# The last node tile of a graph layer in another order, and its normalised rows added by ScalarE

## The chip, the cores and the metric

The kernel runs on one core of a Trainium2 chip. The metric is the device time of one execution in microseconds (us); a run reports the time of the core from launch to end, and the median over the runs is compared.

## The reference

The input x has 625 rows (nodes) of 1024 numbers, with 20,000 edges in two relations. One graph layer and one expert layer follow each other, all in fp32:

```python
x = x + gnn(layernorm(x), edges)         # gnn(h) = h + elu(rgcn(t5norm(h))) @ wo
x = x + ffn(layernorm(x))

# rgcn:  out = n @ W_root + bias          (F = 286 columns)
#        for r in 0, 1:  out += segment_mean over edges of relation r of (n[src] @ W_rel[r])
# ffn:   shared = mean over 2 of  gelu(x @ sW1 + sb1) @ sW2 + sb2      (hidden 256)
#        gates  = x @ rW + rb;  top 2 of 8 experts, softmax of the two
#        moe    = sum of the two experts' gelu(x @ W1 + b1) @ W2 + b2, weighted
```

After the graph layer a row is therefore y = x + layernorm(x) + elu(...) @ wo, and its layer norm (called x3 below) is the input of the gates, the shared experts and the routed experts.

## The kernel before, in words

The 625 rows are T = 5 tiles of 128 rows (the last has 113). Matmuls that need fp32 accuracy are made of a high and a low part of each operand, three products for one (`hilo`, L1277, whose matmuls have line L1283). The high part is made by ScalarE as a rounding copy, the low part by VectorE as a difference, so each operand passes ScalarE, then VectorE, then TensorE.

Each engine has its own instruction stream, written out by hand and executed in order; engines wait for each other with counting semaphores. There is no planner: the order of the work is the order of the code. The stages are these.

1. **Group loop** (to about 86 us). The adjacency counts are built from 40 groups of 500 edges: VectorE compares (L958), TensorE counts (L1359), VectorE adds (L968). Between the groups TensorE projects the tiles with the relation weights. ScalarE scales the projections out of PSUM (`h_out`, L711, one per tile), and afterwards splits the router weights (L735) and the output weights (`unit_hi`, L688; VectorE's part is `unit_lo`, L497).
2. **Graph tiles** (86 to about 152 us), a loop over s. TensorE aggregates tile s: `aggregate(s, r, ...)` (L1394) multiplies the counts of relation r with the projections, relation 1 in two column halves. It adds the root product, transposes the ELU of tile s-1 (`elu_t`, L1403) and multiplies it with wo (`output`, L1409, matmuls L1283 and L1419). VectorE computes the ELU (L1060 to L1079, with ScalarE's exponential at L779), makes the low parts of the transposed ELU (L1043, L1045, behind ScalarE's L765, L766), adds the output to `y_acc` (L1086) and takes the row sums (`stats`, L885, L887). GpSimd turns the sums to scales (`row_scale`, L577 to L581), ScalarE writes the normalised rows x3 (`rows_out`, L754), SyncE stores them to DRAM (L421), TensorE transposes them (`rows_t`, L1293), ScalarE and VectorE split them (`split_rows` L676, `split_rows_lo` L893).
3. Before `y_acc` gets an output, it must hold x + layernorm(x). Five GpSimd instructions do this, one per tile (L594, semaphore `s_xh`), after GpSimd has cleared `late` (L590), which waits for the end of the counts.
4. **Gates and shared experts** (142 to about 194 us). `up_half(e, m, a)` is 24 matmuls: shared expert e, hidden half m, node half a. `gates(a)` (L1427) is 16. The shared weights sW1 are loaded by SyncE (L424) and split by `split_hi(e)` (ScalarE, L745) and `split_lo(e)` (VectorE, L1033). VectorE and TensorE then make the routing tables (L1099 to L1165).
5. **Expert tiles** (187 to 321 us), NT = 17 tiles of 128 routed rows: `tile_rows` transposes gathered rows (L1531), ScalarE copies them (`rows_t_out`, L807, semaphore `r_x`), `tile_up` multiplies with W1 (L1541), VectorE copies the result (`keep_u`, L1231), `tile_hidden` transposes it (L1549), ScalarE applies the GELU, `tile_down` multiplies with W2 (L1283), whose parts are split by `w2_hi` (L837) and `w2_lo` (L1214).
6. **Closing blocks** (321 us to the end): ten blocks of shared down products, to which the gathered expert rows are added.

The order of TensorE around the last graph tile is, before: `up_half(0,0,0)`, `elu_t(4)`, `output(4)`, `rows_t` of tile 3, `up_half(0,1,0)`, `gates(0)`, `rows_t` of tile 4, `gates(1)`, `up_half(0,0,1)`. That of VectorE after the ELU of tile 4: add output 3, stats 3, low parts of ELU tile 4, low parts of rows 3, add output 4, stats 4, low parts of rows 4, `split_lo(1)`. That of ScalarE after the copies of ELU tile 4: rows out 3, split rows 3, rows out 4, split rows 4, `split_hi(1)`.

Of the kernel before, what the change touches and what calls it, by code (L numbers as in the profile page):

```python
# [13 lines left out]
F32 = mybir.dt.float32  # L14
# [4 lines left out]
ALU = mybir.AluOpType  # L19
ACT = mybir.ActivationFunctionType  # L20
# [18 lines left out]
def program(nc, x, src, dst, rel, ln_w, w_rel, w_root, conv_b, wo, rw, rb, w1, b1, w2, b2, sw1, sb1, sw2, sb2, out):  # L39
# [39 lines left out]
    with ctx:  # L79
# [3 lines left out]
        def sem(name):  # L83
            return ctx.enter_context(nc.semaphore(name))
# [209 lines left out]
        s_scale = sem("s_scale")  # L294
        s_xh = sem("s_xh")
        s_n = sem("s_n")
        s_xr = sem("s_xr")
# [19 lines left out]
        s_ylo = sem("s_ylo")  # L317
        s_o = sem("s_o")
        s_x2 = sem("s_xtwo")
        s_x3 = sem("s_xthree")  # L320
# [184 lines left out]
        def _(pool):  # L505
# [63 lines left out]
            pool.wait_ge(s_p, own.n)  # L569
            own.mark(pool.tensor_scalar(nmr[:, :], nmr[:, :], -1.0, None, ALU.mult))  # L570
            pool.wait_ge(s_p, own.n)

# [18 lines left out]

            for t in range(T):
                r = rows[t]
                pool.tensor_scalar(y_acc[0:r, t, :], y_acc[0:r, t, :], rstd_1[0:r, t:t + 1], nmr[0:r, t:t + 1],  # L594
                                   ALU.mult, ALU.add).then_inc(s_xh, 1)
            for t in range(T):
# [69 lines left out]
        def _(act):  # L666
# [38 lines left out]
            def h_out(t):  # L705
# [3 lines left out]
                if t in (0, 3):  # L709
                    act.wait_ge(s_scale, 1 + t // 3)  # L710
                act.activation(h_rel[t][0:rows[t], :, 0:F], ps[h_bank(t)][0:rows[t], :, 0:F], ACT.Copy,  # L711
                               scale=scale[0:rows[t], t:t + 1]).then_inc(s_hs, 1)

            centre(0)
            split_rows(0, 0)
# [14 lines left out]
            h_out(1)  # L730
            split_rows(4, 4)
            for t in range(2, T):
                h_out(t)
            act.wait_ge(s_small, 32)
            act.activation(rw_hl[:, :, 0, :], rw_sb[:, :, :], ACT.Copy).then_inc(s_rw, 1)  # L735
# [21 lines left out]
            for s in range(T + 2):  # L757
                if 2 <= s != T:
                    rows_out(s - 2)
                t = s - 1  # L760
                if 0 <= t < T:
                    act.wait_ge(s_yt, t + 1)
                    if t >= 1:
                        act.wait_ge(s_o, t)
                    act.activation(yt_hl[0][:, :, 0:rows[t]], yt_bank(t)[:, 0:KF, 0:rows[t]], ACT.Copy)  # L765
                    act.activation(yt_tail[0:TAIL, 0:rows[t]], yt_bank(t)[0:TAIL, KF, 0:rows[t]],  # L766
                                   ACT.Copy).then_inc(s_yhi, 1)
                if s == T:
                    rows_out(s - 2)
                t = s - 2  # L770
                if 0 <= t < T:
                    split_rows(t, T + t)
                if s == T - 1:
                    act.wait_ge(s_root, 1)
                    split_hi(0, False)
                if s < T:
                    r = rows[s]
                    act.wait_ge(s_m, s + 1)
                    act.activation(e_sb[0:r, :], m_sb[0:r, :], ACT.Exp).then_inc(s_e, 1)  # L779

            act.wait_ge(s_o, T)
            split_hi(1, False)
            act.wait_ge(s_gt, 1)
# [89 lines left out]
        def _(dve):  # L873
# [160 lines left out]


            dve.wait_ge(s_convb, 16)
            dve.wait_ge(s_scale, 2)
            for s in range(T + 2):
                t = s - 1
                if 0 <= t < T:  # L1040
                    dve.wait_ge(s_yhi, t + 1)
                    r, mids = rows[t], slice(T_GAP, T_GAP + FT)
                    dve.tensor_tensor(yt_hl[1][:, :, 0:r], yt_bank(t)[:, 0:KF, 0:r],  # L1043
                                      yt_hl[0][:, :, 0:r].bitcast(F32), ALU.subtract)
                    dve.tensor_tensor(yt_tail[mids, 0:r], yt_bank(t)[mids, KF, 0:r],  # L1045
                                      yt_tail[mids, 0:r].bitcast(F32), ALU.subtract).then_inc(s_ylo, 1)
                t = s - 2
                if 0 <= t < T:
                    split_rows_lo(t, T + t)
# [31 lines left out]
                t = s - 1  # L1081
                if 0 <= t < T:
                    r = rows[t]
                    dve.wait_ge(s_o, t + 1)
                    dve.wait_ge(s_xh, t + 1)
                    dve.tensor_tensor(y_acc[0:r, t, :], y_acc[0:r, t, :],  # L1086
                                      ps[0][0:r, :, :].rearrange("p a n -> p (a n)"), ALU.add).then_inc(s_x2, 1)
                    stats(t, T + t, s_x2, t + 1)

            split_lo(1, False)  # L1090

# [109 lines left out]
            for q in range(2, 4):  # L1201
                hidden_scale(q)
            for q in range(2, 4):
                hidden_lo(q)

# [26 lines left out]

            keep_u(0)
            w2_lo(0, rings[0])
            tile_lo(0)
# [40 lines left out]
        def _(pe):  # L1276
# [111 lines left out]

            def aggregate(t, r, tiles, start=True, stop=True):

                cols = slice(t * P, t * P + rows[t])
                for at, o in agg_views(t)[1][r]:
                    for s in tiles:
                        ins = pe.matmul(o, a_t[0:rows[s], s, r, cols], h_rel[s][0:rows[s], r, at:at + o.shape[1]],  # L1394
                                        start=start and s == tiles[0], stop=stop and s == tiles[-1])
                return ins
# [10 lines left out]
            def output(t):  # L1407
# [6 lines left out]
                for h in range(2):  # L1414
# [4 lines left out]
                    ins = pe.matmul(ps[0][0:rows[t], h, :], yt_tail[0:TAIL, 0:rows[t]], wo_tail[0:TAIL, cols],  # L1419
                                    start=False, stop=True)  # L1420
                ins.then_inc(s_o, 1)

# [8 lines left out]

            def up_half(e, m, a):

                return hilo(hidden_bank(KH * e + m)[:, a, 0:NL],
                            [((sw1_hl[e][0][:, k, m * P:(m + 1) * P], sw1_hl[e][1][:, k, m * P:(m + 1) * P]),
                              (xt[:, 0, k, a * NL:(a + 1) * NL], xt[:, 1, k, a * NL:(a + 1) * NL]))
                             for k in range(KD)])

            pe.wait_ge(s_lo, 3)
            slot0, slot1 = (2, 3, 4), (0, 1)  # L1440
            for s in range(T - 1):
# [6 lines left out]
                elif s >= 2:  # L1448
                    root(s)
                aggregate(s, 0, slot0 + slot1)  # L1450
                if s >= 1:
                    elu_t(s - 1)
                if s >= 2:
                    rows_t(x3, s_x3, s - 2, T + s - 2)
                aggregate(s, 1, slot0 + slot1).then_inc(s_agg, 1)
                if s >= 1:
# [21 lines left out]
            pe.wait_ge(s_lo, U_SW1 + 1)  # L1478
            up_half(0, 0, 0)
            elu_t(T - 1)  # L1480
            output(T - 1)
            rows_t(x3, s_x3, T - 2, 2 * T - 2)
            up_half(0, 1, 0)
            pe.wait_ge(s_rw, 2)
            pe.wait_ge(s_x2, T)
            gates(0)
            rows_t(x3, s_x3, T - 1, 2 * T - 1)
            pe.wait_ge(s_xlo, 2 * T)
# [78 lines left out]
            pe.wait_ge(s_tab, 1)  # L1567
            ring_next = ring_of(0)
            pe.wait_ge(f_g, 2)
            tile_rows(0)  # L1570
            up_half(1, 1, 1).then_inc(f_h, 1)
            for e in range(2):
# [65 lines left out]
```

## Time and profile before

| | |
|---|---|
| runs | 358.68, 360.81, 360.97 us; median 360.81 |
| profiled execution | 361.2 us, span from first to last instruction 359.5 us |
| TensorE matmuls busy | 323.9 us, 90% of the span |
| VectorE busy | 238.1 us, 66% |
| ScalarE busy | 126.1 us, 35% |
| GpSimd busy | 79.7 us, 22% |
| mean granted TensorE clock | 0.989 |

The profile is of one execution. The page names engines PE (TensorE matmuls), PEld (its weight loads), DVE (VectorE), ACT (ScalarE), POOL (GpSimd) and SP (SyncE). "L1283" is line 1283 of the kernel; for a helper such as `hilo` it is the helper's line, so groups of one line can belong to several callers and are told apart by shapes and by time. A wait is shown before the instruction that ended it, with the engine, tile and line that released it. Matmuls overlap in the pipeline, so a group's duration in the timeline is a little longer than its share of the chain of waits, in which the pieces follow each other without overlap.

### The profile page before, as it was taken

Reading aid. Unit: us, or ns where it says so; the run is one execution under the profiler, and the core shown is the slowest. Engines: PE = TensorE matmul, PEld = TensorE weight load, DVE = VectorE, ACT = ScalarE, POOL = GpSimd, SP = SyncE. Lnnn points to the kernel's source line nnn. Section 1 sums busy time; section 2 is a strip of 40 time slices with the busy share of each in tenths; the row PEclk is TensorE's granted clock in tenths of the full one; section 3 lists DMA queues with packets and bytes.
Section 4 is the critical chain, followed back from the end, with each engine's and each line's share of the span. In section 5 each row is a group of like instructions: output and inputs, shape, how many; then the busy total and the mean of one; then the engine's idle time right before and its main releaser. Section 6 shows DMA issues by size and latency. Waiting matters only on the chain.

```text
span 359.5 us, 5738 instructions
## 1 busy us (share of the span) xinstructions
PE 323.9 (90%) x1904; PEld 278.1 (77%) x1904; DVE 238.1 (66%) x460; ACT 126.1 (35%) x170; POOL 79.7 (22%) x96
## 2 busy tenths in 40 slices
PE   1799998888799999677989799999899999999995
PEld 1699886667688988565988688888788888877873
DVE  2999999996666556443644565846666457563785
ACT  2667110040113313223306557546455456440000
POOL 5734010003610110110021133222342221003730
PEclk9999999999999999998999899999999999999999
DMA  8950050000001136467023149479697994114993
GB/s 254 317 154 3 2 158 1 3 1 13 5 0 58 60 96 208 162 248 255 21 68 110 58 129 334 169 287 357 260 336 245 369 415 147 61 69 152 313 397 116
DMA packets 26754, 57.59 MB, mean 160 GB/s; under 512 B 2702, under 2 KB 16282, under 8 KB 26725
## 3 DMA queue, kind: packets, MB, share of 16 engines
q1 hardware_dynamic: 20198, 33.89, 27.9%
q0 software_dynamic: 3888, 14.16, 11.8%
q10 hardware_dynamic: 2638, 9.17, 6.5%
q8 instruction: 16, 0.26, 0.3%
q14 instruction: 14, 0.11, 0.1%
HBM read 66.25 MB, written 14.03 MB: 223 GB/s over the span
## 4 chain that ended last, share of the span: by engine, by line
PE 66%; DVE 18%; issue 6%; DMA 3%; ACT 3%; DVEq 3%; ACTq 0%; POOL 0%; POOLq 0%
PE ps L1283 33%; PE ps L1541 16%; PE ps L1394 6%; PE ps L1531 4%; DVE work L958 4%; DVE arena_r L924 3%; DVEq L971 2%; DMA sw_raw<-in_src 2%; PE ps L1293 2%; DVE sw_raw L958 1%; DVE st L885 1%; DVE big L968 1%; DMA big<-xrow,tok_i 1%; PE ps L1549 1%; PE ps L1427 1%
## 5 line engine op out<-in xcount | busy, mean ns | idle before, releaser
L1283 PE MATMUL ps<-arena_r 128*128 128x512 f32 (+1 forms) x264 | 67.3, 401 | 2.9 <-DVE arena_r L1045 2.9
L1541 PE MATMUL ps<-big,tile 128*128 x272 | 63.5, 388 | 1.4 <-issue 1.4
L1541 PEld LDWEIGHTS ps<-big,tile 128*128 128x128 f32 x272 | 52.6, 194 | 10.1 <-issue 2.3
L1283 PE MATMUL ps<-arena_r,xt 128*128 128x286 f32 (+1 forms) x360 | 59.6, 309 | 0.6 <-DVE arena_r L924 0.6
L1283 PE MATMUL ps<-xt,arena_r 128*128 128x314 f32 (+2 forms) x312 | 59.1, 343 | 0.2 <-DVE xt L1033 0.2
L1283 PEld LDWEIGHTS ps<-arena_r 128*128 128x128 f32 (+1 forms) x264 | 48.0, 188 | 13.4 <-DVE arena_r L1045 3.1
L606 POOL DMA_INDIRECT big<-xrow,tok_i x17 | 33.4, 1966 | 104.8 <-PE ps L1531 79.2
L1283 PEld LDWEIGHTS ps<-xt,arena_r 128*128 128x128 f32 (+1 forms) x312 | 50.1, 187 | 6.3 <-DVE xt L1033 0.4
L1283 PEld LDWEIGHTS ps<-arena_r,xt 128*128 128x128 f32 (+1 forms) x360 | 50.3, 192 | 1.1 <-issue 0.8
L837 ACT ACTIVATE arena_r<-raw 128x2048 fp32r x17 | 32.5, 1910 | 26.9 <-DMA raw<-in_L_ffn_W 16.3
L1214 DVE TENSOR_TENSOR arena_r<-raw,arena_r 128x2048 fp32r<-128x2048 f32 x17 | 38.9, 2286 | 1.0 <-ACT arena_r L837 1.0
L1231 DVE COPY tile<-ps 128x256 f32<-128x256 f32 x17 | 7.2, 426 | 35.1 <-PE ps L1541 35.1
L1394 PE MATMUL ps<-raw,big 128*128 128x287 f32 (+7 forms) x150 | 26.0, 326 | 0.6 <-DVE far_u L1022 0.6
L807 ACT ACTIVATE tile<-ps 128x1024 f32<-128x1024 f32 x17 | 17.4, 1026 | 24.3 <-PE ps L1531 24.3
L1224 DVE COPY work<-ps 128x1024 f32<-128x1024 f32 x17 | 20.8, 1225 | 7.7 <-PE ps L1283 7.6
L1359 PE MATMUL ps<-work,sw_raw 125*128 125x200 f16 x164 | 21.4, 252 | 5.0 <-DVE big L968 4.3
L1394 PEld LDWEIGHTS ps<-raw,big 128*128 128x128 f32 (+2 forms) x150 | 21.6, 187 | 3.6 <-DVE far_u L1022 0.9
L958 DVE TENSOR_TENSOR work<-late,mid 125x800 f16<-125x800 f16 x40 | 23.4, 586 | 0.0
L1359 PEld LDWEIGHTS ps<-work,sw_raw 125*128 125x128 f16 x164 | 12.7, 97 | 12.0 <-DVE work L958 10.8
L615 POOL DMA_INDIRECT big<-yrow,at_i x10 | 12.7, 1266 | 34.4 <-DMA yrow<-work 31.6
L893 DVE TENSOR_TENSOR xt<-ps,xt 128x1024 fp32r<-128x1024 f32 (+1 forms) x10 | 12.0, 1201 | 12.4 <-ACT xt L676 12.3
L1531 PE MATMUL ps<-ident,big 128*128 128x128 f32 x136 | 17.7, 273 | 1.9 <-DMA big<-xrow,tok_i 1.9
(206 smaller groups left out, 359.2 us busy)
## 6 DMA issues: line engine op xcount, KB each, us to landing
big<-in_L_ffn_W SPq DMA_DIRECT2D x19, 1024.0 KB, 7.6
raw<-in_L_ffn_W SPq DMA_DIRECT2D x19, 1024.0 KB, 6.7
yrow<-work ACTq DMA_DIRECT2D x17, 512.0 KB, 3.1
raw<-in_L_gnn_W_rel SPq DMA_DIRECT2D x2, 1144.0 KB, 12.0
y_acc<-in_x SPq DMA_DIRECT2D x4, 512.0 KB, 8.3
xrow<-work SPq DMA_DIRECT2D x4, 512.0 KB, 3.0
raw<-in_L_ffn_sW SPq DMA_DIRECT2D x2, 1024.0 KB, 5.9
sw_raw<-in_L_ffn_sW SPq DMA_DIRECT2D x2, 1024.0 KB, 10.8
```

The lines of the kernel that those rows point to most:

```text
L606: pool.indirect_dma_start(xg[i % 2], None, xrow, bass.IndirectOffsetOnAxis(tok_i[:, i:i + 1], 0)) \
L615: pool.indirect_dma_start(cg[k % NCG], None, yrow, bass.IndirectOffsetOnAxis(at_i[:, j, t:t + 1], 0)) \
L807: act.activation(xg_t, ps[2][:, :, :].rearrange("p a n -> p (a n)"), ACT.Copy).then_inc(r_x, 1)
L837: act.activation(w2_hl[i % 2][0], raw[:, bass.ds(ring * SLOT, UNIT)].rearrange("p (k n) -> p k n", k=KH), ACT.Copy).then_inc(r_w2hi, 1)
L958: return dve.tensor_tensor(hot, columns[0:CE].rearrange("p (q k) c -> p q k c", q=1).to_broadcast(shape), index.rearrange("p (q a c) -> p ...
L1214: dve.tensor_tensor(w2_hl[i % 2][1], raw[:, bass.ds(ring * SLOT, UNIT)].rearrange("p (k n) -> p k n", k=KH), w2_hl[i % 2][0].bitcast(F32), ...
L1224: dve.tensor_copy(y_out[i % 2], down_bank(i)[:, :, :].rearrange("p a n -> p (a n)")).then_inc(r_y, 1)
L1283: ins = pe.matmul(out_ap, a, b, start=start and k == 0, stop=stop and k == n - 1)
L1359: ins = pe.matmul(count_bank(n), src_hot[n % N_SH][:, c // 2, :, c % 2], key_hot[n % N_MH][:, c // 2, :, c % 2], start=c == 0, stop=c == C ...
L1394: ins = pe.matmul(o, a_t[0:rows[s], s, r, cols], h_rel[s][0:rows[s], r, at:at + o.shape[1]], start=start and s == tiles[0], stop=stop and ...
L1531: ins = pe.transpose(ps_rows(None)[:, k, :], xg[i % 2][:, k * P:(k + 1) * P], ident[:, :])
L1541: ins = pe.matmul(ps[1][:, i % 2, 0:HID], xg_t[:, k * P:(k + 1) * P], big[:, bass.ds(ring * UNIT + k * HID, HID)], start=k == 0, stop=k == ...
```

## The change

- The five adds of the normalised rows go from GpSimd (L594) to ScalarE (`add_normed`), as ACTIVATE with scale and bias. One stands before `h_out(2)`, the others behind `h_out(2)`, `h_out(3)`, `h_out(4)`, two behind the last. ScalarE waits once for GpSimd's row scales (`s_rows`).
- At s = 1 the first column half of relation 1's aggregate is issued ahead of `elu_t(0)`.
- Last graph tile, VectorE: the low parts of ELU tile 4 come straight after the add of output 3, ahead of its stats. The output of tile 4 is added in two halves of 512 columns, each followed by its own sums; TensorE signals the first half with `s_oh`. Then come the low parts of rows 3, `split_lo(1)`, and the low parts of rows 4.
- ScalarE: `split_hi(1)` comes after rows out 3, ahead of split rows 3.
- TensorE: the first two shared ups are parted by k (the contraction in 8 steps) and laid around `elu_t(4)`, `output(4)` and the row transposes; `rows_t` of tile 4 comes ahead of `gates(0)`.
- First expert tile: half of `up_half(1,1,1)` is issued ahead of `tile_rows(0)` and of the wait for `f_g` 2. VectorE's last two `hidden_lo` go behind `keep_u(0)`.

The diff, cut to its core:

```diff
-            own.mark(pool.tensor_scalar(nmr[:, :], nmr[:, :], -1.0, None, ALU.mult))
-            pool.wait_ge(s_p, own.n)
+            pool.tensor_scalar(nmr[:, :], nmr[:, :], -1.0, None, ALU.mult).then_inc(s_rows, 1)
...
-            for t in range(T):
-                r = rows[t]
-                pool.tensor_scalar(y_acc[0:r, t, :], y_acc[0:r, t, :], rstd_1[0:r, t:t + 1], nmr[0:r, t:t + 1],
-                                   ALU.mult, ALU.add).then_inc(s_xh, 1)
...
+            def add_normed(t):
+
+                act.activation(y_acc[0:rows[t], t, :], y_acc[0:rows[t], t, :], ACT.Identity,
+                               bias=nmr[0:rows[t], t:t + 1], scale=rstd_1[0:rows[t], t:t + 1]).then_inc(s_xh, 1)
...
             split_rows(4, 4)
+            act.wait_ge(s_rows, 1)
+            add_normed(0)
             for t in range(2, T):
                 h_out(t)
+                add_normed(t - 1)
+            add_normed(T - 1)
...
                 if s == T:
                     rows_out(s - 2)
+                    split_hi(1, False)
...
-            act.wait_ge(s_o, T)
-            split_hi(1, False)
...
+            def add_last_output():
+
+                t, r = T - 1, rows[-1]
+                dve.wait_ge(s_xh, T)
+                for h in range(2):
+                    half = y_acc[0:r, t, h * DH:(h + 1) * DH]
+                    if h == 0:
+                        dve.wait_ge(s_oh, 1)
+                        step(dve.tensor_tensor(half, half, ps[0][0:r, h, :], ALU.add))
+                    else:
+                        dve.wait_ge(s_o, T)
+                        dve.tensor_tensor(half, half, ps[0][0:r, h, :], ALU.add).then_inc(s_x2, 1)
+                        dve.wait_ge(s_x2, T)
+                    v.mark(dve.bn_stats(st[0:r, h, :], half))
+                dve.wait_ge(s_v, v.n)
+                dve.bn_aggr(mv[0:r, t, :], st[0:r, :, :]).then_inc(s_mv, 1)
+                dve.wait_ge(s_mv, 2 * T)
...
             for s in range(T + 2):
-                t = s - 1
-                if 0 <= t < T:
-                    dve.wait_ge(s_yhi, t + 1)
...
+                if 1 <= s < T:
+                    elu_lo(s - 1)
                 t = s - 2
-                if 0 <= t < T:
+                if 0 <= t and s != T:
                     split_rows_lo(t, T + t)
...
                 t = s - 1
-                if 0 <= t < T:
-                    r = rows[t]
-                    dve.wait_ge(s_o, t + 1)
...
+                if 0 <= t < T - 1:
+                    add_output(t)
+                    if t == T - 2:
+                        elu_lo(T - 1)
                     stats(t, T + t, s_x2, t + 1)
-
-            split_lo(1, False)
+                elif t == T - 1:
+                    add_last_output()
+                    split_rows_lo(T - 2, 2 * T - 2)
+                    split_lo(1, False)
...
             for q in range(2, 4):
                 hidden_scale(q)
-            for q in range(2, 4):
-                hidden_lo(q)
...
             keep_u(0)
+            for q in range(2, 4):
+                hidden_lo(q)
             w2_lo(0, rings[0])
...
+                    if t == T - 1 and h == 0:
+                        ins.then_inc(s_oh, 1)
                 ins.then_inc(s_o, 1)
...
                 aggregate(s, 0, slot0 + slot1)
+                if s == 1:
+                    aggregate(s, 1, slot0 + slot1, part=slice(0, 1))
                 if s >= 1:
                     elu_t(s - 1)
...
-                aggregate(s, 1, slot0 + slot1).then_inc(s_agg, 1)
+                aggregate(s, 1, slot0 + slot1, part=slice(1 if s == 1 else 0, 2)).then_inc(s_agg, 1)
...
-            up_half(0, 0, 0)
+            up_half(0, 0, 0, 0, KD - 1)
             elu_t(T - 1)
+            up_half(0, 0, 0, KD - 1, KD)
+            up_half(0, 1, 0, 0, 2)
             output(T - 1)
+            up_half(0, 1, 0, 2, 4)
             rows_t(x3, s_x3, T - 2, 2 * T - 2)
-            up_half(0, 1, 0)
+            up_half(0, 1, 0, 4, KD)
+            rows_t(x3, s_x3, T - 1, 2 * T - 1)
             pe.wait_ge(s_rw, 2)
             pe.wait_ge(s_x2, T)
             gates(0)
-            rows_t(x3, s_x3, T - 1, 2 * T - 1)
             pe.wait_ge(s_xlo, 2 * T)
             gates(1).then_inc(s_gt, 1)
...
             ring_next = ring_of(0)
+            up_half(1, 1, 1, 0, KD // 2)
             pe.wait_ge(f_g, 2)
             tile_rows(0)
-            up_half(1, 1, 1).then_inc(f_h, 1)
+            up_half(1, 1, 1, KD // 2, KD).then_inc(f_h, 1)
```

## Rows read from the trace of the kernel before

**Rows 1.** Waits of TensorE, 86 to 206 us; us in total, times, longest.

```profile
PE ps L1283 <- DVE arena_r L1045: 2.9, 1, 2.9
PE ps L1403 <- DVE mid L1079: 2.2, 1, 2.2
PE ps L1427 <- DVE xt L893: 2.2, 1, 2.2
PE ps L1531 <- DMA big<-xrow,tok_i: 1.9, 1, 1.9
PE ps L1549 <- DVE tile L1231: 1.6, 1, 1.6
PE ps L1293 <- ACT work L754: 1.6, 1, 1.6
...
PE ps L1541 <- issue: 0.4, 1, 0.4
```

**Rows 2.** The page: clock in 40 slices; issues of the sW1 loads.

```profile
PEclk9999999999999999998999899999999999999999
...
raw<-in_L_ffn_sW SPq DMA_DIRECT2D x2, 1024.0 KB, 5.9
```

**Rows 3.** Timeline of TensorE, 141 to 168 us: start, us, engine, line, operation.

```profile
141.77 3.72 PE L1283 MATMUL ps<-xt,arena_r 128*128 128x314 f32 x24
145.32 0.46 PE L1403 MATMUL ps<-ident,mid 113*128 113x113 f32 x3
...
156.64 2.44 PE L1427 MATMUL ps<-xt,rw_hl 128*16 128x314 f32 x16
...
163.88 4.01 PE L1427 MATMUL ps<-xt,rw_hl 128*16 128x314 f32 x16 [2.23 <-DVE xt L893]
```

**Rows 4.** Chain of waits over the span: start, us, what ran.

```profile
96.98 2.46 PE ps L1394 x20
...
156.53 1.30 DVE st L885 x2
...
159.37 1.25 ACT work L754
...
184.56 4.64 DMA big<-xrow,tok_i
...
200.70 5.40 PE ps L1541 x16
...
209.98 3.45 PE ps L1541 x16
```

**Rows 5.** Timeline of ScalarE, 60 to 200 us.

```profile
73.45 0.74 ACT L711 ACTIVATE raw<-ps,scale 113x572 f32<-113x572 f32 x1 [16.75 <-PE ps L1283]
...
198.40 1.00 ACT L807 ACTIVATE tile<-ps 128x1024 f32<-128x1024 f32 x1
```

**Rows 6.** Timeline of VectorE, 86 to 168 us.

```profile
86.67 4.42 DVE L497 TENSOR_TENSOR arena_r<-tile,arena_r 128x2048 fp32r<-128x2048 f32 x2
...
94.16 0.53 DVE L1070 TENSOR_SCALAR mid<-mid 128x286 f32<-128x286 f32 x1
...
95.27 0.88 DVE L1074 SCALAR_TENSOR_TENSOR mid<-mid 128x256 f32<-128x256 f32 x1 [0.37 <-ACT mid L779]
...
98.03 0.28 DVE L1045 TENSOR_TENSOR arena_r<-ps,arena_r 30x128 fp32r<-30x128 f32 x1
...
101.72 0.31 DVE L1070 TENSOR_SCALAR mid<-mid 128x286 f32<-128x286 f32 x1
...
102.61 0.42 DVE L1074 SCALAR_TENSOR_TENSOR mid<-mid 128x256 f32<-128x256 f32 x1 [0.37 <-ACT mid L779]
...
145.12 1.21 DVE L1086 TENSOR_TENSOR y_acc<-y_acc,ps 128x1024 f32<-128x1024 f32 x1
...
162.73 1.10 DVE L893 TENSOR_TENSOR xt<-ps,xt 128x904 fp32r<-128x904 f32 x1 [4.67 <-ACT xt L676]
164.45 2.29 DVE L1033 TENSOR_TENSOR arena_r<-raw,arena_r 128x2048 fp32r<-128x2048 f32 x1 [0.62 <-ACT arena_r L745]
```

More of the change, by code:

```diff
@@ L295, in program @@
         s_xh = sem("s_xh")
+        s_rows = sem("s_rows")
         s_n = sem("s_n")
@@ L318, in program @@
         s_o = sem("s_o")
+        s_oh = sem("s_ohalf")
         s_x2 = sem("s_xtwo")
@@ L1033, in split_lo, with elu_lo, add_output @@
                 dve.tensor_tensor(lo_v, raw_v, hi_v.bitcast(F32), ALU.subtract).then_inc(s_lo, 1)
+            def elu_lo(t):
+                dve.wait_ge(s_yhi, t + 1)
+                r, mids = rows[t], slice(T_GAP, T_GAP + FT)
+                dve.tensor_tensor(yt_hl[1][:, :, 0:r], yt_bank(t)[:, 0:KF, 0:r],
+                                  yt_hl[0][:, :, 0:r].bitcast(F32), ALU.subtract)
+                dve.tensor_tensor(yt_tail[mids, 0:r], yt_bank(t)[mids, KF, 0:r],
+                                  yt_tail[mids, 0:r].bitcast(F32), ALU.subtract).then_inc(s_ylo, 1)
+            def add_output(t):
+                r = rows[t]
+                dve.wait_ge(s_o, t + 1)
+                dve.wait_ge(s_xh, t + 1)
+                dve.tensor_tensor(y_acc[0:r, t, :], y_acc[0:r, t, :],
+                                  ps[0][0:r, :, :].rearrange("p a n -> p (a n)"), ALU.add).then_inc(s_x2, 1)
+            def add_last_output():
[14 more added lines that the diff above has]
+                dve.wait_ge(s_mv, 2 * T)
             dve.wait_ge(s_convb, 16)
@@ L1038, in _ @@
             for s in range(T + 2):
-                t = s - 1
-                if 0 <= t < T:
-                    dve.wait_ge(s_yhi, t + 1)
[L1042 to L1046, printed above, removed]
+                if 1 <= s < T:
+                    elu_lo(s - 1)
                 t = s - 2
-                if 0 <= t < T:
+                if 0 <= t and s != T:
                     split_rows_lo(t, T + t)
@@ L1081, in _ @@
                 t = s - 1
-                if 0 <= t < T:
-                    r = rows[t]
-                    dve.wait_ge(s_o, t + 1)
-                    dve.wait_ge(s_xh, t + 1)
-                    dve.tensor_tensor(y_acc[0:r, t, :], y_acc[0:r, t, :],
-                                      ps[0][0:r, :, :].rearrange("p a n -> p (a n)"), ALU.add).then_inc(s_x2, 1)
+                if 0 <= t < T - 1:
+                    add_output(t)
+                    if t == T - 2:
+                        elu_lo(T - 1)
                     stats(t, T + t, s_x2, t + 1)
-            split_lo(1, False)
+                elif t == T - 1:
+                    add_last_output()
+                    split_rows_lo(T - 2, 2 * T - 2)
+                    split_lo(1, False)
             dve.wait_ge(s_g, 1)
@@ L1387, in root, with aggregate @@
                                        for k in range(KD)], start=whole, stop=whole)
-            def aggregate(t, r, tiles, start=True, stop=True):
+            def aggregate(t, r, tiles, start=True, stop=True, part=slice(0, 2)):
                 cols = slice(t * P, t * P + rows[t])
-                for at, o in agg_views(t)[1][r]:
+                for at, o in agg_views(t)[1][r][part]:
                     for s in tiles:
@@ L1430, in gates, with up_half @@
                 return ins
-            def up_half(e, m, a):
+            def up_half(e, m, a, first=0, last=KD):
                 return hilo(hidden_bank(KH * e + m)[:, a, 0:NL],
@@ L1436, in up_half @@
                               (xt[:, 0, k, a * NL:(a + 1) * NL], xt[:, 1, k, a * NL:(a + 1) * NL]))
-                             for k in range(KD)])
+                             for k in range(first, last)], start=first == 0, stop=last == KD)
             pe.wait_ge(s_lo, 3)
```

## The prediction

> **What bounds the kernel now.** I read the profile in four steps. Part 1 of the page shows TensorE as by far the busiest engine, so the first question is where it still stands idle. The waits of TensorE between 86 and 206 us answer it [rows 1]: one wait each of 2.9, 2.2, 2.2, 1.9, 1.6 and 1.6 us, and 0.4 us put down to issue. The rest of the span has little: in the group loop before 86 us it is VectorE's pace, in the 17 expert tiles from 206 us on and in the closing blocks TensorE goes almost without a gap. Third, the clock: the page's row of granted clock has an 8 among its nines in two slices, those from 162 and from 198 us [rows 2]. In both TensorE had just stood idle twice in short order. Sixteen gate matmuls take 4.01 us there against 2.44 us for the same sixteen earlier [rows 3], and the sixteen of an expert tile 5.40 against 3.45 us [rows 4]. Each slow stretch so costs about 1.57 and 1.95 us more on top of the gaps. Last, for each gap I followed the timelines of VectorE and ScalarE backward, as below. What is to be had is 12.8 us of gaps and 3.5 us of low clock.
>
> All times below are on the clock of the profile of before; a stage that starts earlier keeps its inner distances, so I add up the shift stage by stage.
>
> **The normalised rows.** GpSimd loses five adds, ScalarE gains five of a form it already has: 128x1024 with a scale and a bias per row, 1.25 us [rows 4]. That is 6.2 us of ScalarE, hidden: four of them follow an h_out in the group loop, the first stands before h_out(2), and ScalarE was idle 16.75 us before the last h_out, at 73.45 [rows 5]. Delaying h_out(2) by 1.25 us delays nobody, since the tile-4 projection, its first reader, comes only after h_out(3)'s banks are full. The two last adds push the splits of the output weights back by 2.5 us, to about 79.6 us, and VectorE takes these from 86.67 us on [rows 6]. Were that cover gone, the bill would be those 6.2 us at most. What GpSimd stops doing is visible: at tile 0 the ELU's minimum took 0.53 us and its first combination 0.88, at tile 1 the same two 0.31 and 0.42 [rows 6]. So 0.68 us leave the chain that ends TensorE's 2.2 us wait at L1403 [rows 1]. The Trainium skill's page SBUF — State Buffer, under Who interferes with whom, says that a VectorE instruction with two SBUF inputs contends with a GpSimd one that reads SBUF. Both the long combination and the five adds are of those kinds, and the trace agrees (0.88 against 0.42 us). By a reading in which the two do not disturb each other the 0.68 would be zero.
>
> **The early half aggregation (s=1).** The aggregate of the second relation, 20 records in 2.46 us [rows 4], is parted, and its first half goes ahead of the transposes: 1.23 us now run while the ELU of tile 0 finishes: 94.20 to 95.43. The ELU is done 0.68 earlier, where before the transposes, 0.54 us, ended at 96.98; they now end at 96.30, the second half ends at 97.53. The output needs ScalarE's copies and VectorE's differences, which ended 1.33 us after the transposes before (98.31) [rows 6], so now at 97.63; it starts near 97.70. Before it started at 99.44, when the aggregate ended [rows 4]. Gain 1.75 us. The bounds: 1.23 with no relief from GpSimd, 1.91 with no remaining wait. The statistics and x3 rows of tile 0 hang on VectorE's ELU of tile 1, which moves as much (99.48 to 97.65), so the next waits do not open.
>
> **The last tile (141.8 to 167.9 us).** Twenty-four up matmuls take 3.7 us [rows 3], 0.153 each. Parted:
> - 21 of them end at 145.0, the transposes of tile 4 follow when VectorE's ELU ends, near 145.2 to 145.7 (145.78 before [rows 3]).
> - The remaining three and six of the second up, 1.4 us, run to 147.1. Meanwhile VectorE adds the output of tile 3 (145.12 to 146.33 [rows 6]) and then at once makes tile 4's differences, 0.7 us, where before 1.5 us of statistics stood between. They end at 147.06. The output of tile 4 starts at 147.12, not 148.66.
> - Its first half ends at 148.87, all of it at 150.6. VectorE does tile 3's statistics until 148.6, adds half 0 (half of 1.21, about 0.65), its sums (half of 1.30 [rows 4]), then half 1 at 150.65, its sums and the aggregation: 152.3. From the end of the sums to ScalarE's row output took 1.54 us [rows 4], which gives 153.6.
> - TensorE goes on with six up matmuls, the eight transposes of tile 3 (their rows are ready at 151.2, needed at 151.5) and twelve up matmuls, to 154.25.
> - ScalarE is the one that is late: row output of tile 3 until 151.1, the split of the second shared matrix 151.1 to 153.0, rows of tile 3 split 153.0 to 154.0 (a copy of 1024 columns takes 1.00 [rows 5]), row output of tile 4 to 155.2. The transposes of tile 4 can start at 155.3: a gap of 1.05 us.
> - gates(0) 156.25 to 158.7. Meanwhile ScalarE splits tile 4's rows by 157.2; VectorE does the low part of the second shared matrix 155.3 to 157.6 (2.29 [rows 6]) and then that of tile 4's rows (1.10 [rows 6]) to 158.65. gates(1) starts at 158.7 at full clock and ends at 161.15, where before it ended at 167.9.
> The gain is 6.75 us: 6.69 of gaps and 1.57 of clock less about 1.5 of new short gaps. The split moved ahead needs its load: issued at 138.5, two such landed in 5.9 us at the median [rows 2], so near 146.5 with a neighbour on the queues, 4.5 us ahead of 151.1. The queues: SyncE's row stores follow the row outputs, five microseconds earlier with them; the w2 load behind the second split is freed at 157.6 and used after 185, so its transfer is covered.
>
> **The first expert tile (187.4 to 210 us).** The gather takes 4.64 us [rows 4] from its indices and shifts with them. Twelve up matmuls, 1.8 us, fill the 1.9 us wait for it. They stand behind a register load that before had its time inside the wait; its cost lies between nothing and the 0.4 us of issue before L1541 [rows 1], and I take 0.1, which the wait for the gather still hides, since in the loop the same load shows no gap [rows 4]. The second half then ends at 192.15 instead of 193.93, so the first tile's up ends at 195.6 and its copy (keep_u), no longer behind two differences, at 196.05. The wait of 1.6 us at L1549 goes. What is late next is ScalarE's copy of tile 1's rows, 198.40 to 199.40 [rows 5], queued behind two weight splits that hang on the same up; it moves by 1.75 only, to 197.65. tile_up(1) starts there after a gap of 0.8 us instead of at 200.70 and takes 3.45, not 5.40: it ends at 201.15 instead of 206.10. The differences moved behind the copy end near 197.6 and are first read after the expert loop; the first w2 split follows at once and ends at 199.9, its reader starts at 202.2. Gain 4.95 us (without the clock 3.0). From there the loop and the tail keep their pace, as their loads are issued by their own progress.
>
> **Sum.** 1.75 + 6.75 + 4.95 = 13.45 us. The profiled execution took 361.2 us for its span of 359.5; it becomes 347.7 and 346.0. The median of the runs is 360.81, 0.4 lower, one run 2.1 lower; I leave the forecast at **347.7**.
>
> **Rivals.** (1) The clock still falls in one or both places. For it: two gaps near 1 us remain, each just ahead of work whose speed I count on. Against it: the 2.9 us gap at 145.8 was followed by no fall [rows 1, 2], and the falls came after two gaps of 1.6 to 2.2 us close together. Price 1.57 to 3.52 us: 349.3 to 351.2; chance 0.17. The Trainium skill's page TensorE: Matmul & The Clock Gate, under What's actually happening, says the low clock is the default and activity releases it; by that rule filling gaps is doubly paid, and the two slow stretches here agree (4.01 against 2.44 us).
> (2) The tile start gains nothing but the filled 1.8 us, because tile_up(1) is held by something that the waits do not show behind L1549. For: ScalarE's queue is full there. Against: its rows are seen to end at 199.40. Price 3.2: 350.9; chance 0.08.
> (3) The last tile's fill fails: ScalarE stands at the moved split with the load late, everything for tile 4 behind it. Then the 6.75 are lost and the time is 354.5, and at a landing some 3 us later again 357.5, within 1% of before. It decides from a landing after 151.1; the load would have to take 12.6 us against 5.9. Chance 0.05.
> (4) Slower than before: TensorE's clock stays at its lower level into the expert loop, as the shorter halves leave it less dense at 187 to 201 us. A tile of 7.34 us would cost up to 7.3 more; from two such tiles on the gain is used up, three give 369. Against it: there is less idle time, not more. Chance 0.02.
>
> **Numbers.** The forecast has 0.68. The range takes in the bounds of the costs (down to 345: no new gaps in the middle, one low run; up to 353: rivals 1 and 2 together). Faster by over 1%, about what a measurement of this kernel can tell from no change, 0.94; within 1% 0.04; slower 0.02.
>
> **What would show it.** In the profile of after: no wait over 1.2 us on TensorE between 90 and 195; tile 0's first combination at 0.42 us; output of tile 4 about 0.1 us behind the up matmuls; a wait for ScalarE's row output of about 1 us before the last transposes; both gates at 2.4 us; no 8 in the row of the clock after 150 us; the first expert tiles' ups both at 3.45 us with a gap below 1 us. I am wrong if the group loop or the expert loop has lengthened, or if a wait over 1.5 us stands where I have 1.05 or 0.8.

## The result and the profile after

The changed kernel took 346.82 us, the median of ten runs (346.38 to 347.55), against 360.52 us for the kernel before in the same session. Three more executions, the profiled one among them, took 347.71, 347.81 and 349.35 us. The ratio is 0.9631, with a 95% interval of 0.9602 to 0.9660; two slow runs of the kernel before, 365.58 and 365.63 us, are left out of it. The forecast was 347.7 us, worked out from profiled executions: the one of the changed kernel took 347.71 us, with a span of 345.9 us where the forecast said 346.0.

TensorE's waits tell the story first. This is the view of [rows 1], of the kernel after over its whole span: us in total, times, longest.

```profile
...
PE ps L1327 <- DVE xt L898: 1.2, 1, 1.2
PE ps L1582 <- ACT tile L812: 1.0, 1, 1.0
...
```

The six waits of 1.6 to 2.9 us of [rows 1] are gone. The longest two after 86 us are the two that the prediction left over, 1.25 and 0.99 us. The clock row of the page, which answers to [rows 2], no longer has an 8:

```profile
PEclk9999999999999999999999999999999999999999
```

The line numbers of after are a little higher: `hilo` is L1317, the aggregates L1428, the ELU transposes L1437, the gates L1463, the row transposes L1327, the expert up L1582. The timeline of TensorE through tile 0 and the last tile, with start, us, engine, line and operation:

```profile
...
96.26 0.55 PE L1437 MATMUL ps<-ident,mid 128*128 128x128 f32 x3 [0.34 <-DVE mid L1113]
...
98.20 1.65 PE L1317 MATMUL ps<-arena_r 128*128 128x512 f32 x6 [0.16 <-DVE arena_r L1047]
...
140.60 3.26 PE L1317 MATMUL ps<-xt,arena_r 128*128 128x314 f32 x21
...
144.36 1.53 PE L1317 MATMUL ps<-xt,arena_r 128*128 128x314 f32 x9
145.90 1.65 PE L1317 MATMUL ps<-arena_r 128*113 128x512 f32 x6
...
154.15 0.96 PE L1327 MATMUL ps<-ident,work 113*128 113x113 f32 x8 [1.25 <-DVE xt L898]
154.88 4.86 PE L1463 MATMUL ps<-xt,rw_hl 128*16 128x314 f32 x32
```

The output of tile 4 (145.90) follows the nine up matmuls directly, and both sets of gates run as one group of 32 in 4.86 us. In [rows 3] the second set alone took 4.01 us.

I read the gain off as distances between the starts and ends that the two timelines give for the same instructions:

| stage | before | after | gain | forecast |
|---|---|---|---|---|
| start of the aggregates to start of output 0 | 12.54 | 11.06 | 1.48 | 1.75 |
| from there to the first shared up | 42.59 | 42.40 | 0.19 | 0 |
| first shared up to end of the gates | 26.12 | 19.14 | 6.98 | 6.75 |
| end of the gates to the third expert up | 41.93 | 37.25 | 4.68 | 4.95 |
| from there to the end | 149.7 | 148.9 | 0.8 | 0 |
| start to the aggregates | 86.64 | 87.14 | -0.5 | 0 |

The sum is 13.6 us, the difference of the spans. In the kernel before, output 0 starts at 99.18 us by the timeline, while the last aggregate still drains:

```profile
99.18 1.65 PE L1283 MATMUL ps<-arena_r 128*128 128x512 f32 x6
```

The prediction took 99.44, where the chain of waits lets the output follow without overlap.

### The profile page after: what moved, and what is told of

Same layout as the page of the kernel before. It is cut to its first block, busy times and chain, and to the rows that moved or that the text cites. A ratio compares the mean times of both kernels' runs of the same rounds, so it can differ in the third digit from the quotient of the medians.

```text
span 345.9 us, 5736 instructions
## 1 busy us (share of the span) xinstructions
PE 321.3 (93%) x1904; PEld 276.9 (80%) x1904; DVE 236.7 (68%) x461; ACT 131.3 (38%) x175; POOL 71.5 (21%) x91
## 4 chain that ended last, share of the span: by engine, by line
PE 68%; DVE 12%; ACT 7%; issue 6%; DVEq 3%; DMA 3%; POOL 0%; SPq 0%; ACTq 0%
PE ps L1317 35%; PE ps L1582 16%; PE ps L1428 5%; PE ps L1572 4%; DVE work L963 4%; DMA raw<-in_L_gnn_W_rel 3%; PE ps L1327 2%; ACT arena_r L692 2%; DVEq L976 2%; DVE sw_raw L963 2%; DVE big L973 1%; PE ps L1463 1%; PE ps L1590 1%; ACT tile L699 1%; ACT arena_r L751 1%
## 5 line engine op out<-in xcount | busy, mean ns | idle before, releaser
L1317 PE MATMUL ps<-arena_r 128*128 128x512 f32 (+1 forms) x264 | 67.3, 401 | 0.2 <-DVE arena_r L1047 0.2
L1582 PE MATMUL ps<-big,tile 128*128 x272 | 61.8, 380 | 1.4 <-ACT tile L812 1.0
L1317 PE MATMUL ps<-arena_r,xt 128*128 128x286 f32 (+1 forms) x360 | 60.1, 311 | 0.3 <-ACT raw L708 0.2
L1317 PE MATMUL ps<-xt,arena_r 128*128 128x314 f32 (+2 forms) x312 | 59.7, 343 | 0.2 <-DVE xt L1038 0.2
L1582 PEld LDWEIGHTS ps<-big,tile 128*128 128x128 f32 x272 | 51.4, 190 | 9.6 <-issue 2.2
L1317 PEld LDWEIGHTS ps<-arena_r 128*128 128x128 f32 (+1 forms) x264 | 48.0, 188 | 10.9 <-DVE arena_r L1047 0.6
L1317 PEld LDWEIGHTS ps<-xt,arena_r 128*128 128x128 f32 (+1 forms) x312 | 50.2, 187 | 6.4 <-DVE xt L1038 0.4
L603 POOL DMA_INDIRECT big<-xrow,tok_i x17 | 31.5, 1855 | 100.1 <-PE ps L1572 75.8
L1317 PEld LDWEIGHTS ps<-arena_r,xt 128*128 128x128 f32 (+1 forms) x360 | 50.7, 193 | 1.2 <-ACT raw L708 0.4
L1428 PE MATMUL ps<-raw,big 128*128 128x287 f32 (+7 forms) x150 | 26.0, 326 | 0.6 <-DVE far_u L1027 0.6
L1428 PEld LDWEIGHTS ps<-raw,big 128*128 128x128 f32 (+2 forms) x150 | 21.7, 187 | 3.7 <-DVE far_u L1027 0.9
L612 POOL DMA_INDIRECT big<-yrow,at_i x10 | 14.7, 1466 | 34.4 <-DMA yrow<-work 31.6
L673 ACT ACTIVATE xt<-ps 128x1024 fp32r<-128x1024 f32 (+1 forms) x10 | 10.1, 1006 | 22.1 <-PE ps L1327 22.1
L1294 DVE SCALAR_TENSOR_TENSOR y_acc<-big,pr,y_acc 128x1024 f32<-128x1024 f32 (+1 forms) x10 | 12.8, 1284 | 8.0 <-DMA big<-yrow,at_i 7.2
```

What stands on the lines that cost most here:

```text
L603: pool.indirect_dma_start(xg[i % 2], None, xrow, bass.IndirectOffsetOnAxis(tok_i[:, i:i + 1], 0)) \
L612: pool.indirect_dma_start(cg[k % NCG], None, yrow, bass.IndirectOffsetOnAxis(at_i[:, j, t:t + 1], 0)) \
L1317: ins = pe.matmul(out_ap, a, b, start=start and k == 0, stop=stop and k == n - 1)
L1582: ins = pe.matmul(ps[1][:, i % 2, 0:HID], xg_t[:, k * P:(k + 1) * P], big[:, bass.ds(ring * UNIT + k * HID, HID)], start=k == 0, stop=k == ...
```

## The experiments

"Distance" below is always a stage of this table, read from the profile of the run. It is sharper than the times, which scatter by about 1 us.

**The adds back on GpSimd.**

```diff
-                add_normed(t - 1)
...
+            for t in range(T):
+                r = rows[t]
+                pool.tensor_scalar(y_acc[0:r, t, :], y_acc[0:r, t, :], rstd_1[0:r, t:t + 1], nmr[0:r, t:t + 1],
+                                   ALU.mult, ALU.add).then_inc(s_xh, 1)
```

> The changed kernel with the five adds of the normalised rows back on GpSimd, all else as changed. My theory: beside them VectorE's minimum and first combination of tile 0's ELU take 0.53 and 0.88 us again, the transposes of tile 0 start some 0.68 us later, and the time goes from 346.8 to 347.5 us. Rival A (the two engines do not disturb each other, the 0.88 us had another cause): both stay at 0.32 and 0.43 us, 346.8 us. Rival B (ScalarE's adds in the group loop cost something that this gives back): below 346.5 us.

Measured: 347.97 us, or 347.89 us without one run of 372.1 us, whose mean granted clock was 0.856 where the other five had 0.997 or more; why it fell so far is open. The first stage grew from 11.06 to 11.74 us, so by 0.68. VectorE's timeline in this run:

```profile
93.98 0.53 DVE L1105 TENSOR_SCALAR mid<-mid 128x286 f32<-128x286 f32 x1
...
95.09 0.88 DVE L1109 SCALAR_TENSOR_TENSOR mid<-mid 128x256 f32<-128x256 f32 x1 [0.37 <-ACT mid L787]
```

Both durations of [rows 6] are back. In the changed kernel the combination takes 0.43 us:

```profile
95.55 0.43 DVE L1108 SCALAR_TENSOR_TENSOR mid<-mid 128x256 f32<-128x256 f32 x1 [0.36 <-ACT mid L786]
```

This is the theory and not rival A, and rival B is out as well: in the changed kernel ScalarE does the five adds in 6.0 us between 48 and 77 us, and VectorE's and TensorE's busy times from 34 to 80 us stayed at 45.6 and 41.5 us against 45.9 and 41.6 in the kernel before.

**The aggregate in one piece.**

```diff
-                if s == 1:
-                    aggregate(s, 1, slot0 + slot1, part=slice(0, 1))
...
-                aggregate(s, 1, slot0 + slot1, part=slice(1 if s == 1 else 0, 2)).then_inc(s_agg, 1)
+                aggregate(s, 1, slot0 + slot1, part=slice(0, 2)).then_inc(s_agg, 1)
```

> The changed kernel with the aggregate of relation 1 at s = 1 in one piece again, behind the transposes. My theory: TensorE waits 1.6 us for tile 0's ELU instead of 0.3, the aggregate ends at 99.3 instead of 98.0 us and the output starts 1.1 us later than now: 347.9 us. Rival (the wait for the low parts, or the VectorE chain of the next tiles, sets the pace and not TensorE): at most 0.2 us, 347.0 us.

Measured: 347.66 us, the wait for tile 0's ELU at 1.56 us. The transposes start 9.12 us after the first aggregate in both kernels, and the output starts 11.86 instead of 11.06 us after it: 0.80 us later, 0.3 less than I expected. The medians differ by 0.8 as well. The rival is out.

**The last tile in the old order.**

```diff
-            up_half(0, 0, 0, 0, KD - 1)
+            up_half(0, 0, 0)
             elu_t(T - 1)
-            up_half(0, 0, 0, KD - 1, KD)
-            up_half(0, 1, 0, 0, 2)
             output(T - 1)
...
```

The first gates stand ahead of the last row transposes again, the output of tile 4 is added in one piece, its low parts come behind the statistics of tile 3, and the second shared split comes last, on VectorE and ScalarE.

> The changed kernel with the last graph tile in the old order on TensorE, VectorE and ScalarE (ups in one piece, low parts behind the statistics, one add, second shared split last, last row transposes behind the first gates). My theory: the three waits of 2.9, 1.6 and 2.2 us and the slow gates (4.0 us for sixteen) come back, 7.0 us more: 353.8 us. Rival A (the clock does not fall, since the earlier stages leave less idle): gates 2.4 us each, 352.2 us. Rival B (part of this gain was given by the other edits): under 351 us.

Measured: 356.25 us (354.39 to 358.25), 2.4 us above my number and above every rival. The page's clock row and TensorE's timeline show why:

```profile
PEclk9999999999999999796999999999999999999998
```

```profile
147.15 2.90 PE L1313 MATMUL ps<-arena_r 128*113 128x512 f32 x6 [2.88 <-DVE arena_r L1048]
...
165.03 4.37 PE L1459 MATMUL ps<-xt,rw_hl 128*16 128x314 f32 x16 [2.23 <-DVE xt L899]
```

The same wait of 2.9 us as in [rows 1] was here followed by six output matmuls in 2.90 instead of 1.66 us. So the clock fell twice in this stage, not once.

**The same with the waits filled.** This separates the waits from the clock. TensorE gets products that nobody reads, into a bank that is overwritten later, 12 in the first wait and 6 and 9 in the other two:

```diff
             elu_t(T - 1)
+            for _ in range(12):
+                pe.matmul(ps[3][:, 1, 0:P], ident[:, :], ident[:, :], start=True, stop=True)
             output(T - 1)
```

> The changed kernel with the last graph tile in the old order, as in the run last_tile_as_before (356.25 us), and unread products in the three long waits that this brings back. My theory: that run missed my 353.8 us because the clock fell at more places, and longer, than in the profile of before. With the waits filled only the waits themselves are left: 5.4 us over the changed kernel, 352.4 us, with a scatter of about 1 us. Rival (the old order costs more for another reason, a load or a queue): it stays at 356 us.

Measured: 352.25 us, all six runs between 352.12 and 352.41. In the profile the stage from the first shared up to the end of the gates is 24.59 us, 5.45 more than in the changed kernel: the 5.4 us of waits. The scatter of 4 us is gone with the clock's falls. TensorE does some 6 us more work and the kernel is 4.0 us faster than without it, on another chip.

**The first expert tile in the old order.**

```diff
-            up_half(1, 1, 1, 0, KD // 2)
             pe.wait_ge(f_g, 2)
             tile_rows(0)
-            up_half(1, 1, 1, KD // 2, KD).then_inc(f_h, 1)
+            up_half(1, 1, 1).then_inc(f_h, 1)
...
-            keep_u(0)
             for q in range(2, 4):
                 hidden_lo(q)
+            keep_u(0)
```

> The changed kernel with the last up in one piece behind the first rows, and the first copy (keep_u) behind the two differences again. My theory: waits of 1.9, 1.6 and 0.4 us and a slow second expert up (5.4 us instead of 3.7) come back, 4.7 us more: 351.5 us. Rival A (the clock stays up): 349.7 us. Rival B (only the filled wait counts, the copy's place is worth nothing): 348.6 us.

Measured: 352.73 us (351.57 to 353.51), 1.2 us above my number. The distance from the gates to the third up grew by 4.5 us. The waits are those of before, but the clock fell at another of them:

```profile
181.22 1.06 PE L1572 MATMUL ps<-ident,big 128*128 128x128 f32 x8 [1.89 <-DMA big<-xrow,tok_i]
182.04 5.24 PE L1317 MATMUL ps<-xt,arena_r 128*128 128x314 f32 x24
...
194.09 3.71 PE L1582 MATMUL ps<-big,tile 128*128 x16 [0.42 <-issue]
```

After the gather the 24 ups took 5.24 us, in the timeline of the kernel before 3.74; the second expert up, 5.40 us in [rows 4], took 3.71 here.

**The kernel before, five waits filled.**

```diff
             elu_t(T - 1)
+            for _ in range(12):
+                pe.matmul(ps[3][:, 1, 0:P], ident[:, :], ident[:, :], start=True, stop=True)
             output(T - 1)
```

In the same way 6 stand ahead of the last row transposes, 9 ahead of the second gates, 7 ahead of `tile_rows(0)` and 6 ahead of `tile_hidden(0)`.

> The kernel before, in its old order, with products that nobody reads (40 fp32 products of 128 columns, 8.5 us of TensorE) put into its five long waits after 145 us. My theory: the waits stay, but the clock has no reason to fall. The two slow stretches (1.6 and 2.0 us) vanish although TensorE does more, so 357.2 us against 360.8, the run-to-run scatter of 358 to 365 us shrinks to about 1 us, and the gates take 2.4 and the second expert up 3.5 to 3.7 us. Rival A (the slow stretches come from what the matmuls read or from the code, not from standing idle): no change of the slow rows, 360.8 us or, with products late for a wait, up to 2 us more. Rival B (the clock falls by any wait of TensorE, filled or not): the same scatter as before.

Measured: 357.57 us (356.3 to 358.79, twelve runs) against 361.33 us for the kernel before on the same chip (357.79 to 366.2, 17 runs; 361.18 us without the three above 364 us, so 3.6 us are gained). The slow rows are gone, as the timeline shows:

```profile
165.32 2.45 PE L1427 MATMUL ps<-xt,rw_hl 128*16 128x314 f32 x16 [0.20 <-DVE xt L893]
...
200.39 3.71 PE L1547 MATMUL ps<-big,tile 128*128 x16 [0.43 <-issue]
```

Rivals A and B fall. The scatter did not shrink as far as I wrote, and the trace shows where the clock still fell:

```profile
96.21 0.55 PE L1403 MATMUL ps<-ident,mid 128*128 128x128 f32 x3 [2.23 <-DVE mid L1079]
96.59 4.28 PE L1394 MATMUL ps<-raw,big 128*128 128x143 f32 x20
```

Behind tile 0's wait, which I had not filled, the 20 aggregate records took 4.28 us instead of 2.62.

**The sixth wait filled too.**

```diff
+                if s == 1:
+                    for _ in range(9):
+                        pe.matmul(ps[0][:, 0, 0:P], ident[:, :], ident[:, :], start=True, stop=True)
                 if s >= 1:
                     elu_t(s - 1)
```

> The kernel before with unread products in its five long waits after 145 us and, new, nine more in the 2.2 us wait ahead of tile 0's transposes. My theory: what scatter the kernel with five filled waits had left (356.3 to 358.8 us, the higher ones at a granted clock of 0.994) came from the clock falling behind this sixth wait, so now all runs lie within 1 us of 356.5 us at a clock of 0.997 or more. Rival (the rest of the scatter has another source, such as the closing blocks or the loads): the same 2.5 us of scatter, median 357.6.

Measured: 356.92 us (356.71 to 357.98), the granted clock 1.00 in five runs and 0.997 in one. This is the kernel before without its clock falls, 3.2 us faster than the kernel before on the same chip (360.13 us, eleven runs). The kernel before had a mean clock of 0.971 to 0.994 in all of its 39 runs beside these kernels, and in the 17 of one chip its time went with it: 357.8 us at 0.994, 359.5 and 359.9 at 0.990, 361.1 to 362.7 at 0.981 to 0.984, 366.2 at 0.975.

**The copy late.** The changed kernel with only the place of `keep_u(0)` undone (the second half of the diff above).

> The changed kernel with the first copy of the hidden rows (keep_u) behind the two differences again, all else as changed. My theory: the copy ends at 189.7 instead of 187.9 us, but ScalarE's copy of tile 1's rows ends at 189.4 anyway, so the second expert up starts only 0.6 to 1.0 us later: 347.8 us, and 1.7 us more in those runs in which the clock falls. Rival A (the place of the copy is worth the whole wait it was named for, with the clock 3.1 us): 350 us. Rival B (ScalarE alone sets the start): 347.0 us.

Measured: 347.88 us; the distance to the third up grew by 1.16 us, the wait before the hidden transposes is 1.5 us and the clock stays at 1.0. Rivals A and B fall: the place of the copy is worth 1.2 us here, 0.2 more than my upper figure; 0.42 us of issue before the second up, which the changed kernel does not show, came with the wait.

**The last output added whole.**

```diff
-                    add_last_output()
+                    add_output(t)
+                    stats(t, T + t, s_x2, t + 1)
```

> The changed kernel with the output of the last tile added in one piece of 1024 columns and its sums behind it. My theory: ScalarE, whose own queue made it late by 0.2 us only, now waits for the sums, which end 1.1 us later; the last row transposes start 0.9 us later: 347.7 us, and the wait before them grows from 1.25 to about 1.1 plus 1.0 us. Rival (ScalarE's queue, with the second shared split in it, sets the pace and the halves give nothing): 346.8 us.

Measured: 347.84 us against 347.00 for the control; one of the six runs took 351.06 us at a clock of 0.992. The middle stage is 0.79 us longer, and the wait changed its releaser:

```profile
PE ps L1328 <- ACT work L760: 2.0, 1, 2.0
```

So the halves are worth 0.8 us; with them VectorE's row split is last, without them the sums are.

**The first gates ahead of the last rows.**

```diff
-            rows_t(x3, s_x3, T - 1, 2 * T - 1)
             pe.wait_ge(s_rw, 2)
             pe.wait_ge(s_x2, T)
             gates(0)
+            rows_t(x3, s_x3, T - 1, 2 * T - 1)
```

> The changed kernel with the first gates ahead of the transposes of tile 4's rows, as before the change. My theory: the 1.25 us wait before the transposes is filled, but they start 1.2 us later, and ScalarE's and VectorE's splits behind them then stand in the open: a wait of about 2.1 us before the second gates, 0.9 us more in all, 347.9 us, or 349.5 where the clock falls. Rival (filling the 1.25 us wait pays, as VectorE is late anyway with the shared split): 346.5 us.

Measured: 347.44 us; the wait of 1.25 us became one of 2.16 us before the second gates, the middle stage 0.85 us longer, and one of the four runs took 350.85 us at a clock of 0.991. In the profile the wait is

```profile
157.44 2.47 PE L1463 MATMUL ps<-xt,rw_hl 128*16 128x314 f32 x16 [2.16 <-DVE xt L898]
```

**The control, and a version that might be better.** The control is the changed kernel itself.

> The changed kernel once more, as the control on the chip on which the next kernels run: 346.8 us by all theories, with a scatter of about 1 us, as no wait is long enough for TensorE's clock to fall.

Measured: 347.00 us (345.98 to 347.58), clock 0.997 to 1.0. The middle stage is 19.14 us again. The other version moves the second shared split behind all row splits and a copy of gathered rows forward:

```diff
                     rows_out(s - 2)
-                    split_hi(1, False)
...
+            split_hi(1, False)
             act.wait_ge(s_gt, 1)
...
             hidden_hi(2)
-            hidden_hi(3)
             rows_t_out(1)
+            hidden_hi(3)
```

> A version that might beat both: the changed kernel with the second shared split (high and low part) moved behind all row splits again on ScalarE and VectorE, and ScalarE's copy of tile 1's gathered rows put ahead of one of the two hidden splits. My theory: the last row transposes start 0.45 us earlier, the second gates 0.3 to 0.5 us earlier, the second expert up 0.2 to 0.3 us earlier: 346.1 us. Rival A (the other chain, rows of tile 3 through VectorE, ends at the same time): no change in the middle, 346.6 us. Rival B (the split moved back delays the first w2 load, or the up that reads it): 347 us or more.

Measured: 346.44 us (345.89 to 347.65), the lowest median of all. The middle stage is 18.73 instead of 19.14 us, and the wait before the last row transposes is

```profile
153.13 0.99 PE L1327 MATMUL ps<-ident,work 113*128 113x113 f32 x8 [0.83 <-ACT work L760]
```

instead of 1.25 us, released by ScalarE's row output and no longer by VectorE. The expert stage gained nothing that can be told: the wait before the second up is 0.99 us, as in the profile of after. The ratio to before, 0.9598 (0.9552 to 0.9645), overlaps that of the control, 0.9609 (0.9563 to 0.9655), so the 0.4 us are shown by the distance alone.

## Why the prediction was right, and where not

- **Normalised rows on ScalarE.** 0.68 us forecast, 0.68 us when undone. ScalarE's five adds held up neither VectorE nor TensorE in the group loop. The Trainium skill's page SBUF — State Buffer, under Who interferes with whom, names just this pair, a VectorE instruction with two SBUF inputs beside a GpSimd one that reads SBUF; the trace agrees (0.88 against 0.43 us).
- **Early half aggregate.** 1.48 us for the stage, where I forecast 1.75. Output 0 starts 11.06 us after the aggregates, just as worked out (97.70 less 86.64). The 0.27 us are missing at the other end: I took the old start from the chain of waits, 99.44, where the timeline has 99.18. Six output matmuls that follow at once begin while the group ahead of them still drains; behind a wait it has drained, and that overlap is gone. Undone alone the early half gives back 0.80 us. The stage behind it gave 0.19 us that I had put at nothing.
- **Last tile.** 6.98 of 6.75 us. The transposes of tile 4 start 13.55 us after the first shared up, where I had 13.53, but for a reason that I had left out. I named ScalarE's row output, and TensorE waits there for the low parts of tile 3's rows on VectorE too (`s_xlo`), which ended last:

```profile
152.57 1.23 ACT L760 ACTIVATE work<-y_acc,nmr,rstd 113x1024 f32<-113x1024 f32 x1
...
152.78 1.23 DVE L898 TENSOR_TENSOR xt<-ps,xt 128x1024 fp32r<-128x1024 f32 x1 [1.64 <-ACT xt L673]
```

  The two ended 0.2 us apart, so the time came out right by luck. The wait was 1.25 us and not 1.05 because TensorE's ups ended 0.2 us earlier than I had them.
- **First expert tile.** 4.68 of 4.95 us. The gap before the second up is 0.99 us where I had 0.8, and that up took 3.72 us where I had 3.45:

```profile
189.55 3.72 PE L1582 MATMUL ps<-big,tile 128*128 x16 [0.99 <-ACT tile L812]
```

  The 3.45 us are the share in the chain of a group that follows at once; behind a wait it takes about 0.27 us longer, which the 3.71 us of the busy kernels show as well. It is the same oversight as at the early half aggregate. Filling the gather wait cost no register load: the ups stand without a gap.
- **The step that failed: the clock's term.** I took 3.52 us from one profile. Part of it was not the clock: the 1.95 us compare an up behind a wait (5.40) with one that follows at once (3.45). With the waits filled the same up takes 3.71 us and the second gates 2.49, so the two falls cost 1.69 and 1.52 us, 3.2 together. Nor was the pattern right. I argued in rival 1 that the clock falls after two close waits of 1.6 to 2.2 us and did not after the 2.9 us one [rows 1, 2]. The second fall came after waits of 1.62 and 0.43 us; the 1.9 us one lay ten microseconds before. The runs showed falls behind five of the six waits: after 2.88 us in one run, after 1.89 us in another, after the 2.23 us at tile 0 in a third, and after the 2.23 and 1.62 us in the kernel before. In other profiles the waits of 2.88, 1.89 and 1.62 us and that at tile 0 passed without one. What the falls cost is therefore a draw. On one chip six filled waits saved 3.2 us of the median, on another five saved 3.6. That my 3.52 lies between them is luck of the profiled execution. The order itself is worth 10.1 us: from the aggregates to the third expert up the kernel before takes 119.93 us with its waits filled, the changed kernel 109.85. My terms without the clock give 9.93.
- **The Trainium skill's page TensorE: Matmul & The Clock Gate, under What's actually happening**, says the low clock is the default and activity releases it. The filled waits are a direct case: some 9 us of unread products made the kernel before 3.6 us faster.
- **Not forecast, and not the change's:** the last stage was 0.8 us shorter. It took between 148.3 and 150.0 us in the fourteen profiles, whatever the order, and 149.5 in the control. Part of that is a wait before one expert up, 0.94 us in the kernel before (at 253.99 us) and 0.38 at the same tile of after, 0.91 in the control, 1.44 in the version with the split last, and none in five others. I take it for the arrival of a W1 load; that was not tested.

## What to carry to other kernels

Where one engine is busy nine tenths of the time, list its waits, find for each what is last on the other engines, and move work that is already allowed into it; then follow the same chain once more to find the next wait, which here came out to 0.2 us. Follow every engine that the step waits for, as two may end close together. Count a group that will stand behind a wait at its length behind a wait, here about 0.27 us more than its share in the chain. Where the waits of TensorE reach 1.6 us, count the clock in, and count it as a range over runs and not from one profile: it was about a quarter of this gain and most of the scatter. A pair of runs with the waits filled by unread products tells the waits' own price from the clock's.

## What the runs showed of the hardware

- TensorE's granted clock fell from 2.4 to 1.2 GHz behind single waits of 1.9 to 2.9 us, in some executions and not in others. In the 19 runs of the changed kernel, whose profiles show no wait after 86 us over 1.25 us, the mean clock was 0.997 or more. With one wait of 2.0 or 2.2 us put back, one run of six and one of four had 0.992 and 0.991.
- VectorE beside GpSimd's adds was slowed in instructions with two SBUF inputs (the combination, 0.88 us instead of 0.43; the 30x1024 difference of the output weights, 2.11 instead of 1.22) and in one with a single SBUF input, the minimum of 128x286 (0.53 instead of 0.31). The maximum right behind it, of the same shape, took 0.29 us beside them and 0.30 without, and the 128x2048 difference, which had begun before the first add, 2.28 us in both.
